# Causal self-attention taken two heads at a time, in the two halves of the array

## The diff under test

Two heads become a pair, and a step is a pair and a tile of query tokens: 32 steps instead of 64 units. The score products of the two heads stand next to each other, on rows 0 to 63 and 64 to 127, into two banks each of two sets; the value products alternate between the heads, into partitions 0 to 63 and 64 to 127 of one bank, and are issued in the third step (t = 2) of the next pair. Each head of a pair has one bank for its transposes, lag two steps. The negation and the reciprocal are one instruction for both heads. Q chunk i + 2 is projected during pair i, with 6, 7, 0 and 11 products in its four steps, so two chunks are ready ahead of the stage instead of one. ScalarE issues the copies of two steps ago before the exponentials, other than in the third step.

```diff
@@ -103,8 +103,8 @@
         q2T = region(96, 16).rearrange("p (c n) -> p c n", n=N)
         k2T = region(144, 16).rearrange("p (c n) -> p c n", n=N)
         v2 = region(198, 16).rearrange("p (t c) -> p t c", c=D)
-        sa_p = [region(136 + 2 * b, 2) for b in range(4)]
-        sa_pT = [region(32 + 8 * b, 8).rearrange("p (k n) -> p k n", n=N) for b in range(2)]
+        sa_p = [[region(128 + 4 * b + 2 * j, 2) for j in range(2)] for b in range(4)]
+        sa_pT = [region(32 + 8 * j, 8).rearrange("p (k n) -> p k n", n=N) for j in range(2)]
         sa_out = pair(48, 16, N)
         mask = region(164, 2)
         sa_max, sa_neg, sa_sum, sa_inv = [region(160 + 0.25 * k, 0.25) for k in range(4)]
@@ -326,11 +326,16 @@
 
 
 
-        SA_FIRST = 2 * DC + 1
-        SA_BANKS = 3
-        Q_PER_UNIT = 4
-        SA_UNITS = H2 * TT
-        SA_LAG = 3
+        SA_FIRST = 2 * DC + 2
+        PAIRS = H2 // 2
+        SA_STEPS = PAIRS * TT
+        SA_LAG = 2
+        SA_OUT, SA_Q = 4, 5
+        Q_ITEMS = (0, 6, 13, 13, 24)
+
+        def sa_bank(k, j):
+
+            return 2 * (k % 2) + j
 
 
         f_jobs = [(m, j) for j in range(4) for m in ("gate", "up")]
@@ -439,28 +444,41 @@
                     split_w(W_SA + DC + 2 * n + 1)
                 elif n < 2 * DC:
                     split_w(W_PROJ + n - DC)
-            for k in range(SA_UNITS + 9):
-                if k < SA_UNITS:
-                    L = (k % TT + 1) * P
-                    act.wait_ge(sa_masked, k + 1)
-                    at_least(act, sa_turned, k - 3)
-                    nc.scalar.activation(sa_p[k % 4][:, 0:L], ps[:, k % SA_BANKS, 0:L], ACT.Exp, bias=sa_neg[:, k:k + 1],
-                                         scale=DH2 ** -0.5, accum_out=sa_sum[:, k:k + 1]).then_inc(sa_exp, 1)
-                    if k % 8 == 24 // Q_PER_UNIT and k // 8 + 1 < DC:
-                        projection_out(2 * DC + 1 + k // 8, SA_BANKS)
+            def pair_exponentials(k):
+
+                L = (k % TT + 1) * P
+                act.wait_ge(sa_masked, k + 1)
+                at_least(act, sa_turned, 2 * (k - 3))
+                for j in range(2):
+                    nc.scalar.activation(sa_p[k % 4][j][:, 0:L], ps[:, sa_bank(k, j), 0:L], ACT.Exp,
+                                         bias=sa_neg[:, 2 * k + j:2 * k + j + 1], scale=DH2 ** -0.5,
+                                         accum_out=sa_sum[:, 2 * k + j:2 * k + j + 1]).then_inc(sa_exp, 1)
+
+            def pair_turned_out(m):
+
+                i, t = divmod(m, TT)
+                at_least(act, sa_pv, i)
+                for j in range(2):
+                    act.wait_ge(sa_turned, 2 * m + j + 1)
+                    nc.scalar.activation(sa_pT[j][:, 0:t + 1, t * P:(t + 1) * P],
+                                         ps[:, WORK + j, 0:(t + 1) * P].rearrange("p (k n) -> p k n", n=P),
+                                         ACT.Copy).then_inc(sa_turned_out, 1)
+
+            for k in range(SA_STEPS + SA_LAG + 1):
+                i, t = divmod(k, TT)
                 m = k - SA_LAG
-                if 0 <= m < SA_UNITS:
-                    h, t = divmod(m, TT)
-                    act.wait_ge(sa_turned, m + 1)
-                    at_least(act, sa_pv, h - 1)
-                    nc.scalar.activation(sa_pT[h % 2][:, 0:t + 1, t * P:(t + 1) * P],
-                                         ps[:, WORK + m % 2, 0:(t + 1) * P].rearrange("p (k n) -> p k n", n=P),
-                                         ACT.Copy).then_inc(sa_turned_out, 1)
-                if k >= 16 and k % 8 == 0 or k == SA_UNITS + 8:
-                    i = k // 8 - 2
-                    act.wait_ge(sa_pv, 2 * i + 2)
-                    nc.scalar.activation(sa_out[0][:, i], ps[:, OUTS + i % 2, :], ACT.Copy,
+                if 0 <= m < SA_STEPS and t != 2:
+                    pair_turned_out(m)
+                if k < SA_STEPS:
+                    pair_exponentials(k)
+                if 0 <= m < SA_STEPS and t == 2:
+                    pair_turned_out(m)
+                if t == 2 and i >= 1:
+                    act.wait_ge(sa_pv, i)
+                    nc.scalar.activation(sa_out[0][:, i - 1], ps[:, SA_OUT, :], ACT.Copy,
                                          scale=ACT_SCALE).then_inc(sa_out_hi, 1)
+                if t == TT - 1 and i + 2 < PAIRS:
+                    projection_out(SA_FIRST + i, SA_Q)
 
             def f_high(n, way):
                 if way is short:
@@ -529,26 +547,31 @@
                 else:
                     split_w(W_PROJ + n - DC)
             dve.wait_ge(mask_ready, 2)
-            for k in range(SA_UNITS + 9):
-                if k < SA_UNITS:
+            for k in range(SA_STEPS + SA_LAG + 2):
+                i, t = divmod(k, TT)
+                if k < SA_STEPS:
                     L = (k % TT + 1) * P
-                    s_ = ps[:, k % SA_BANKS, 0:L]
                     dve.wait_ge(sa_scores, k + 1)
-                    step(nc.vector.tensor_tensor_reduce(out=s_, in0=s_, in1=mask[:, 4 * P - L:4 * P], scale=1.0, scalar=-3e38,
-                                                        op0=ALU.add, op1=ALU.max, accum_out=sa_max[:, k:k + 1]))
-                    nc.vector.tensor_scalar(sa_neg[:, k:k + 1], sa_max[:, k:k + 1], -(DH2 ** -0.5), None, ALU.mult)\
-                        .then_inc(sa_masked, 1)
-                if 1 <= k <= SA_UNITS:
-                    m = k - 1
+                    for j in range(2):
+                        s_ = ps[:, sa_bank(k, j), 0:L]
+                        maxed = nc.vector.tensor_tensor_reduce(out=s_, in0=s_, in1=mask[:, 4 * P - L:4 * P], scale=1.0,
+                                                               scalar=-3e38, op0=ALU.add, op1=ALU.max,
+                                                               accum_out=sa_max[:, 2 * k + j:2 * k + j + 1])
+                    step(maxed)
+                    nc.vector.tensor_scalar(sa_neg[:, 2 * k:2 * k + 2], sa_max[:, 2 * k:2 * k + 2], -(DH2 ** -0.5), None,
+                                            ALU.mult).then_inc(sa_masked, 1)
+                m = k - 1
+                if 0 <= m < SA_STEPS:
                     L = (m % TT + 1) * P
-                    dve.wait_ge(sa_exp, m + 1)
-                    step(nc.vector.reciprocal(sa_inv[:, m:m + 1], sa_sum[:, m:m + 1]))
-                    nc.vector.tensor_scalar(sa_p[m % 4][:, 0:L], sa_p[m % 4][:, 0:L], sa_inv[:, m:m + 1], None,
-                                            ALU.mult).then_inc(sa_norm, 1)
-                if k >= 16 and k % 8 == 0 or k == SA_UNITS + 8:
-                    i = k // 8 - 2
-                    dve.wait_ge(sa_out_hi, i + 1)
-                    nc.vector.scalar_tensor_tensor(sa_out[1][:, i], ps[:, OUTS + i % 2, :], ACT_SCALE, sa_out[0][:, i],
+                    dve.wait_ge(sa_exp, 2 * m + 2)
+                    step(nc.vector.reciprocal(sa_inv[:, 2 * m:2 * m + 2], sa_sum[:, 2 * m:2 * m + 2]))
+                    for j in range(2):
+                        p_ = sa_p[m % 4][j][:, 0:L]
+                        nc.vector.tensor_scalar(p_, p_, sa_inv[:, 2 * m + j:2 * m + j + 1], None,
+                                                ALU.mult).then_inc(sa_norm, 1)
+                if t == TT - 1 and i >= 1:
+                    dve.wait_ge(sa_out_hi, i)
+                    nc.vector.scalar_tensor_tensor(sa_out[1][:, i - 1], ps[:, SA_OUT, :], ACT_SCALE, sa_out[0][:, i - 1],
                                                    ALU.mult, ALU.subtract).then_inc(sa_out_split, 1)
 
             def f_check(n):
@@ -658,41 +681,44 @@
                 if n % 2 == 0 and n // 2 + 1 < TT:
                     transpose_tokens(n // 2 + 1, FRONT_LN2, norm_b, 1)
 
-            for k in range(SA_UNITS + SA_LAG + 3):
-                if k < SA_UNITS:
-                    h, t = divmod(k, TT)
-                    if k % 8 == 0:
-                        pe.wait_ge(work_out, SA_FIRST + k // 8)
-                    at_least(pe, sa_exp, k - SA_BANKS + 1)
-                    rows = slice(64 * (h % 2), 64 * (h % 2) + 64)
-                    nc.tensor.matmul(ps[:, k % SA_BANKS, 0:(t + 1) * P], q2T[rows, h // 2, t * P:(t + 1) * P],
-                                     k2T[rows, h // 2, 0:(t + 1) * P], start=True, stop=True).then_inc(sa_scores, 1)
-                    if k // 8 + 1 < DC:
-                        for i in range(k % 8 * Q_PER_UNIT, min(3 * DC, (k % 8 + 1) * Q_PER_UNIT)):
-                            projection_item(SA_FIRST + k // 8, i, SA_BANKS)
+            for k in range(SA_STEPS + SA_LAG + 1):
+                i, t = divmod(k, TT)
+                if k < SA_STEPS:
+                    if t == 0:
+                        pe.wait_ge(work_out, SA_FIRST + max(i - 1, 0))
+                    at_least(pe, sa_exp, 2 * (k - 1))
+                    for j in range(2):
+                        rows = slice(64 * j, 64 * j + 64)
```

(47 more changed lines are left out.)

## The computation

```python
def _L0_attn_ref(x, Wqkv, Wproj):          # x: (1, 512, 1024) after the layer norm
    qkv = x @ Wqkv.T
    q, k, v = jnp.split(qkv, 3, axis=2)    # each reshaped to 16 heads of 64
    scores = jnp.einsum('bhqd,bhkd->bhqk', q, k) / jnp.sqrt(jnp.float32(HEAD_DIM))
    causal = jnp.tril(jnp.ones((S, S), dtype=bool))
    scores = jnp.where(causal[None, None, :, :], scores, -jnp.inf)
    weights = jax.nn.softmax(scores, axis=-1)
    out = jnp.einsum('bhqk,bhkd->bhqd', weights, v)
    return out.transpose(0, 2, 1, 3).reshape(B, S, E) @ Wproj.T
```

## The kernel as it stood

| | |
|---|---|
| median of three runs | 2969.97 us (2969.86 to 2970.24) |
| the profiled execution's own time | 2970.29 us |
| its span | 2968.5 us |
| TensorE busy | 2915.4 us (98%) |
| VectorE busy | 2052.8 us (69%) |
| ScalarE busy | 1838.2 us (62%) |
| granted TensorE clock, mean | 0.997 of full |
| self-attention, first score product to the first output projection | 2535.2 to 2685.3 us |

### Its profile

The page is one execution under the profiler, slowest core; times in us unless marked ns, Lnnn a source line. Parts: engine busy times, 40 slices in busy tenths (PEclk is TensorE's granted clock), DMA queues, the critical chain, the costliest instruction groups (busy, mean ns, idle before and its releaser), DMA issues. The chain is left out here.

```text
span 2968.5 us, 56800 instructions
## 1 busy us (share of the span) xinstructions
PE 2915.4 (98%) x22849; PEld 1363.0 (46%) x22849; DVE 2052.8 (69%) x2534; ACT 1838.2 (62%) x3012; POOL 27.8 (1%) x38
## 2 busy tenths in 40 slices
PE   8999999999999999999999999999999969999999
PEld 4544444444444444444444444444444424444444
DVE  7677777777777777777777777777777674456641
ACT  5666666666666666676666666666666644443640
POOL 0000000000000000000000000000000000000110
PEclk9999999999999999999999999999999989999999
DMA  4200000000000000121000000000000004001640
GB/s 182 88 30 29 28 28 28 28 28 28 28 28 32 36 31 29 44 69 61 28 28 28 28 28 28 28 28 28 28 28 28 15 8 150 36 1 58 234 149 30
DMA packets 29565, 139.21 MB, mean 47 GB/s; under 512 B 3488, under 2 KB 3488, under 8 KB 21280
## 3 DMA queue, kind: packets, MB, share of 16 engines
q1 hardware_dynamic: 29472, 137.92, 13.4%
HBM read 135.81 MB, written 2.10 MB: 46 GB/s over the span
## 5 line engine op out<-in xcount | busy, mean ns | idle before, releaser
L1231 PE MATMUL ps<-arena 128*128 128x256 f16 (+1 forms) x11072 | 1825.9, 320 | 8.1 <-DVE arena L1041 4.5
L971 ACT ACTIVATE arena<-ps,arena 128x512 f32<-128x512 f32 x2048 | 1239.5, 688 | 460.9 <-PE ps L1381 448.3
L1231 PEld LDWEIGHTS ps<-arena 128*128 128x128 f16 x11072 | 1042.5, 98 | 934.9 <-issue 362.3
L1200 DVE TENSOR_TENSOR arena<-arena 128x2048 f32<-128x2048 f32 x504 | 1154.0, 2290 | 301.7 <-ACT arena L971 301.7
L1285 PE MATMUL ps<-arena 128*32 128x512 f32 x4096 | 546.4, 605 | 2.3 <-DVE rden L1166 1.4
L1381 PE MATMUL ps<-arena 32*128 32x512 f16 x6144 | 423.4, 378 | 12.3 <-ACT arena L971 12.3
L1159 DVE TENSOR_TENSOR arena<-ps,arena 128x512 f32<-128x512 f32 x248 | 171.3, 691 | 196.8 <-PE ps L1285 196.7
L1381 PEld LDWEIGHTS ps<-arena 32*128 32x128 f16 x6144 | 112.8, 92 | 238.9 <-issue 158.8
L855 ACT ACTIVATE arena<-ps 128x512 f32<-128x512 f32 x128 | 76.4, 597 | 185.2 <-PE ps L1231 185.2
L1285 PEld LDWEIGHTS ps<-arena 128*32 128x32 f32 x4096 | 80.7, 108 | 220.3 <-issue 191.9
L1023 DVE SCALAR_TENSOR_TENSOR arena<-arena 128x1024 f16<-128x1024 f32 x128 | 155.5, 1217 | 7.2 <-ACT arena L849 7.2
(11 more groups left out here) (95 smaller groups left out, 901.2 us busy)
## 6 DMA issues: line engine op xcount, KB each, us to landing
arena<-in_ctx_t SPq DMA_DIRECT2D x64, 1024.0 KB, 4.8
arena<-in_wqkv_t SPq DMA_DIRECT2D x24, 512.0 KB, 3.7
arena<-in_wg_t SPq DMA_DIRECT2D x22, 512.0 KB, 3.5
arena<-in_wu_t SPq DMA_DIRECT2D x22, 512.0 KB, 4.7
arena<-in_wd_t SPq DMA_DIRECT2D x22, 512.0 KB, 4.9
arena<-in_wkv_t SPq DMA_DIRECT2D x16, 512.0 KB, 12.3
arena<-in_wq_t SPq DMA_DIRECT2D x8, 512.0 KB, 9.7
arena<-in_wproj_t SPq DMA_DIRECT2D x8, 512.0 KB, 3.5
```

The source lines that it names most:

```text
L971: nc.scalar.activation(probs[u % 2][:, j], ps[:, SCORES + j, :], ACT.Exp, scale=rs_key[b][:, t, head:head + 1]).then_inc(probs_ready, 1)
L1200: ins = nc.vector.tensor_tensor(acc, acc, p_flat, ALU.add)
L1231: return nc.tensor.matmul(dst, left[a](d), right[b_](d), start=(i == 0), stop=last_item)
```

## A guess before measuring

The prediction took TensorE to bound causal self-attention, 150 of the 2969 us. Halving scores and value products gives 44.7 us, less 7 for weight loads and 8 for the end: about 30 us gained, so 2940 us, range 2929 to 2955.

## Measured

Change in run time: -1.3%.

The median falls from 2969.91 to 2931.16 us (four runs, 2930.19 to 2931.56): a ratio of 0.987 with a 95% interval of 0.9853 to 0.9887, or 38.8 us less; the four runs before lie between 2968.8 and 2970.24 us. The profiled execution took 2931.32 us. The head of its page: the span, then busy time, share and instructions of each engine.

What follows compares the result with a forecast made beforehand.

Steps and rivals of the forecast that it cites:

- TensorE bounds the stage: Causal self-attention, 150 of 2969 us: TensorE's work follows with 3 us of waits in all; ScalarE and VectorE wait for it.
- two heads' products in opposite halves of the array run at the same time: Self-attention score and value products: two heads' products back to back in opposite halves, each pair taking the time of one.
- Halving both groups gives back 44.7 us: Self-attention scores, 51.4 us, and value products, 37.9 us: pairing halves both, giving back 44.7 us.
- 7 us off for weight loads that limit narrow products: Self-attention: some 7 us of gain lost as weight loads, 184 ns each for scores, limit narrow products with short moving time.
- 8 us off for the end of the stage: Last two self-attention pairs: no projection beside them, pace set by the chain from mask to copy, late value products; 8 us lost.
- The reordered copies are off the path: ScalarE's copies in self-attention: their new order was to be off the path, with no term in the gain.
- The projection of Q further ahead is neutral: Q projection: one more runs ahead of self-attention and one fewer in it; neutral, as TensorE's total is the same.
- The strongest rival, that TensorE waits for its single pair of transpose banks: Self-attention: bank copies make TensorE wait 1.5 us or more in each of 32 steps; about 2985 us, chance of slower 0.04.

## Review

### Why the prediction was right, and where it was off

The forecast was 2940 us, with 2929 to 2955 as the range; the kernel took 2931.16. The direction and the main mechanism held, and the gain was 38.8 us where 30 were forecast. Two steps were wrong: the weight loads cost next to nothing, and the order of the copies on ScalarE mattered.

**TensorE bounds the stage.** This held. Before, ScalarE and VectorE waited for TensorE, which waited 3.1 us itself; shortening its work shortened the stage from 150.1 to 106.4 us, 5.3 of it a chunk of Q moved ahead.

**Main cause: two heads' products in opposite halves of the array run at the same time.** With everything else as in the changed kernel, but both heads issued to the same half (the first head's scores are then computed twice, and the value products of the first pair stay in opposite halves), the kernel took 2963.53 us: 32.4 us of the 38.8 came back. In the traces, a score group of 256 keys takes 0.63 us for one head before, 0.63 us for two heads in opposite halves and 1.06 us for two heads in one half; value products take 2.30 us for one head, 2.31 us for two in opposite halves and 4.45 us for two in one half. Pairing the value products alone, in the kernel before, took 13.7 us off. The Trainium skill, TensorEngine Tiling (Array Packing), section Theoretical Speedup, gives up to two times for a dimension of 64 or less; the trace agrees, with 1.9 times for the value products (4.45 to 2.31 us) and 1.7 times for scores of 256 keys (1.06 to 0.63 us).

**Halving both groups gives back 44.7 us.** In busy time 43.7 us were measured (24.8 from scores, 18.9 from value products). Busy times hold modelled ends that overlap the next group; from the start of a group to the start of the next, waits taken out, the two groups fell from 84.0 to 43.2 us, so 40.8 us came back. Nor is all of it due to products that run together. In the kernel with both heads in one half the scores take 40.9 us from start to start, where they took 47.2 before: each group keeps about 0.2 us that doesn't depend on its length, and there are 32 groups instead of 64. Some 6 of the 22.5 us that the scores gave back come from that.

**7 us off for weight loads that limit narrow products.** This step failed: the cost was near 0. The loads run together too: with 184 to 189 ns each, the 128 loads of the scores filled 18.8 us before, 9.9 us after, and 20.2 us when both heads used the same half. At 128 keys, four score instructions with four loads took 0.42 us, as two with two loads had (0.41). The Trainium skill's page TensorEngine Tiling (Array Packing), section Key Properties, says that different tiles can execute weight loads and products in parallel; these loads agree.

**8 us off for the end of the stage.** This was right in kind and a little too large. TensorE's waits in the stage, without the final one of 1.5 us that both kernels have, grew from 3.1 us (2.0 + 0.7 + 0.4) to 7.8 (0.7 + 6.3 + 0.8), and 5.5 of the 7.8 lie in the last two pairs. Between these waits the granted clock fell as well. The timeline of the kernel after, and stretches of its end (length, busy time of PE, PEld, DVE, ACT and POOL, granted clock, DMA share, GB/s):

```profile
2626.93 0.70 PE L692 MATMUL ps<-arena 64*128 64x256 f32 x4
2628.29 1.94 PE L711 MATMUL ps<-ident,arena 128*128 128x128 f32 x8 [0.66 <-DVE arena L570]
2630.16 1.62 PE L692 MATMUL ps<-arena 64*128 64x384 f32 x4
2631.72 2.37 PE L701 MATMUL ps<-arena 128*64 128x512 f32 x16
```

```profile
2624.00:2628.00 4.00, 2.29 (x17) 1.32 (x15) 3.86 (x16) 3.23 (x11) 0.00 (x0) 1.00 0.01 4
2628.00:2632.00 4.00, 3.71 (x14) 2.27 (x16) 2.20 (x11) 2.51 (x9) 0.00 (x0) 0.57 0.01 4
2632.00:2636.00 4.00, 4.00 (x26) 1.79 (x22) 2.26 (x9) 2.18 (x8) 0.00 (x0) 1.00 0.00 0
```

TensorE was busy 2.29 of 4 us at the full clock, and in the next 4 us its granted clock was 0.57, near the 1.2 GHz of its lower level: eight transposes took 1.87 us to the next group instead of 0.93 earlier in the stage, and the scores behind them 1.56 instead of 0.84. That is 1.7 us, and with 4.7 us more waits the end and the start of the pipeline cost 6.4 us, not 8.

**The reordered copies are off the path.** This step failed. With the exponentials put back ahead of the copies, and nothing else changed, TensorE waited 10.8 us for copies, its granted clock was 0.76 over the last 28 us of the stage, and the kernel took 2941.64 us, 10.5 more.

**The projection of Q further ahead is neutral.** This nearly held. Taking it one pair ahead instead of two cost about 2.5 us, with intervals that overlap.

**Transposes.** The forecast gave them no term. From start to start they fell from 25.3 to 21.8 us, with 0.9 us of slow clock in the 21.8. They come in half as many groups, each twice as long; that this is the reason, as for the scores, was not tested by itself.

**The sum.** TensorE's time in the stage, each group from its start to the start of the next and waits by themselves:

| us | before | after |
|---|---|---|
| scores | 47.2 | 24.7 |
| value products | 36.8 | 18.5 |
| transposes | 25.3 | 21.8 |
| projection of Q | 37.0 (seven chunks) | 32.8 (six chunks) |
| waits after the first score product, the final 1.5 among them | 3.8 | 8.6 |
| the stage | 150.1 | 106.4 |

Scores, value products and transposes give back 22.5 + 18.3 + 3.5 us, waits take 4.8, and Q takes 1.1 (4.2 less, where the chunk that moved ahead was 5.3): 38.4, as measured. The clock's 1.7 us are inside the groups. Against the forecast of 30, the halving gave about 4 us less and Q 1 less, while the loads gave 7 more, the waits 3 and the transposes 3.5. So errors of both signs partly cancelled, and that the time stayed in the range, 2.2 us from its lower end, is in part luck.

**The strongest rival, that TensorE waits for its single pair of transpose banks.** It would have given about 2985 us. It did not come about in the middle of the stage: from the second pair to the sixth a pair takes 13.23 us (2549.84 to 2615.99), and TensorE's waits for banks lie before and after that. It is the wait that the order on ScalarE holds off, as the 10.8 us with the exponentials first show.

**Could the new order be the main cause?** No: whole, but with the halves taken away, it left a kernel only 6.4 us faster than before, and with ScalarE's old order the pairing kept 28 of the 38.8 us. Pairing without any part of the new order wasn't tried.

### What to carry to other kernels

A matrix product that uses 64 rows or 64 columns leaves half of TensorE idle unless what stands next in program order can use that half. Put two such products back to back in opposite halves; here two then took the time of one, weight loads included. Count groups as well as columns when small f32 products alternate with products of another shape, since each group paid about 0.2 us here. When TensorE becomes faster, look at which copy frees its banks: the order of the engine that copies decided 10 us here, and after waits at the end the granted clock fell on top.

### What was not expected of the hardware

The kernel issues the first head's score product and then the second's. Each shows as two f32 instructions in the trace, and the heads overlap without any finer interleaving in the program: at 256 keys the four took 0.63 us, as two did for one head. The trace shows them starting in twos, two at 2592.05 and two 0.32 us later; it doesn't tell which of them belong to which head. Weight loads in opposite halves overlap, 9.9 us against 20.2 in one half. A group of small products kept about 0.2 us beside its columns (an estimate from groups of 128 and 256 keys) when it stood between products that use the array otherwise. The Trainium skill, TensorEngine Tiling (Array Packing), section Key Properties, says that changing the tiling mode drains TensorE; these rows fit with that, but don't tell a drain from any other handover.
